# A scan over chunks by pairs of units, with the outputs' first half inside it and its second half behind it

## The chip, the cores and the metric

The kernel runs on one core of one Trainium2 chip. The metric is the device time of one execution in microseconds (us). The kernel before takes 3274.59 us, the median of three runs (3274.35 to 3277.1). The profile shows one further execution of 3282.24 us.

## The reference

The reference is a network of two layers over 2 sequences of 4096 tokens with 256 features. The change touches one part of layer 0, a gated delta rule with 16 heads of 16 features. Per head and token a 16 x 16 state is carried along the sequence:

```
state = alpha_t * state
stored = state @ k_t
state = state + outer(beta_t * (v_t - stored), k_t)
o_t = state @ q_t
out = o * rsqrt(mean(o * o) + 1e-6) * rms_w        # per head
x1 = x + ga * ((out * silu(x @ Wgate)) @ Wout)      # ga: a row of modulation
```

Everything behind x1 (a mixture of 32 experts, a windowed attention, a second mixture) is the same in both kernels.

## The kernel before

The recurrence is computed in chunks of 16 tokens. Three functions do layer 0's attention, one after the other, with a barrier between them: `build_delta_chunks` (L162), `build_state_scan` (L938) and `build_delta_outputs` (L1186).

`build_delta_chunks` prepares, for each chunk and head, rows that the other two need, and writes them to scratch memory: `vw` (v, w, k and q rows), `qkd` (products of queries and keys within a chunk) and `rows` (the projections, the gate among them).

`build_state_scan` runs over 32 tiles of 128 tokens per sequence, 8 chunks each, so 256 steps one behind the other, both sequences side by side (`b` is 0 and 1). The 16 heads are split in four units of 64 columns (`UNITS`, `WIDTH`). The state of a sequence is a 128 x 128 tile, block diagonal by heads (`block_mask`). A step has these parts, on four engines, each of which runs its instructions in the order written:

1. The read (L1073, TensorE): for each of two sequences and four units one product of the rows w and q (128 x 32, stationary) with the state (128 x 64, streamed), into 32 partitions of `read_ps`. Each fp32 product is two records of the trace, each with its weight load.
2. Solved (L1160, VectorE): `u_rows - read_ps`, one instruction per sequence. Its rows hold the solved values and the state's part of the outputs.
3. The decay (L1117, ScalarE): four instructions put `gamma * state` into `write_ps`; it may run as soon as the state is ready.
4. The write (L1082, TensorE): for each sequence and unit a product of the k rows (16 x 64, stationary) with solved (16 x 64), accumulated onto `write_ps`. It waits for the decay and for solved.
5. The masked state (L1165, VectorE), one instruction per sequence; the next step's read waits for it.

Between these stand the turns: in steps 1 to 4 of a tile, TensorE transposes (L1058) one half of the next tile's w or q rows between read and write, and another half behind the write; ScalarE and VectorE copy the turned rows (L1105, L1148). SP loads the next tiles' rows; POOL stores solved to scratch (`solved_u`, `solved_q`, 16 stores per tile) behind each tile (L1039).

`build_delta_outputs` then loads these products again, two tiles of 128 tokens at a time (32 rounds): ScalarE spreads `qkd` to blocks (L1356); TensorE's mix (L1311) multiplies the blocks with `solved_u`, head by head, four 32 x 32 products at a time, 256 records per round; VectorE adds `solved_q` (L1413), ScalarE squares, VectorE sums and inverts, ScalarE takes the root; VectorE multiplies by the norm and the gate (L1426, L1430), to which ScalarE has applied silu (L1372, with a change of its function table). TensorE turns the result (L1321, 4 records), ScalarE copies it (L1378), TensorE projects it with `Wout` (L1330, 8 records), and VectorE adds x (L1438). POOL loads the gate and x and stores x1; SP loads the rest. The stage behind it (`build_token_choice`) starts with SP's load at L1527.

Of the kernel before, what the change touches and what calls it, by code (L numbers as in the profile page):

```python
# [5 lines left out]
F32 = mybir.dt.float32  # L6
# [931 lines left out]
def build_state_scan(nc, d, gamma_last):  # L938

    N = TILE_CHUNKS  # L940
    with ExitStack() as ctx:
# [13 lines left out]
        turn_ps = [ps(f"turn_ps{i}", [P, HALVES, 2 * P]) for i in both]  # L955
        read_ps = [ps(f"read_ps{b}", [P, 512]) for b in range(BATCH)]
        write_ps = [ps(f"write_ps{b}", [P, HALVES, 512]) for b in range(BATCH)]
        consts, cleared = map(sem, ("consts", "cleared"))
        rows_in = [sem(f"rows_in{i}") for i in both]
        wq_in = [sem(f"wq_in{i}") for i in both]  # L960
        out_done = [sem.from_zero(f"out_done{i}") for i in both]
        turned, wq_low, wq_high, gammas_ready = map(sem, ("turned", "wq_low", "wq_high", "gammas_ready"))
# [6 lines left out]

        vw_v = d["vw"].rearrange("(b i p) f -> b i p f", b=BATCH, p=P)  # L970
        vw_c = d["vw"].rearrange("(b i c t) f -> b i t c f", b=BATCH, c=N, t=CHUNK)
        PAIR = BATCH_TILES // 2
# [5 lines left out]
        TURN_AT, COPY_AT, TAKE_AT = 1, 2, 7  # L978

        def rows_of(u):  # L980

            return slice(u * QUAD, u * QUAD + CHUNK)

        def side_of(u):

            return slice(u // HALVES * WIDTH, (u // HALVES + 1) * WIDTH)

        sem.start()
        with nc.Block() as block:
            @block.sync  # L990
            def _(sync):
                sync.dma_start(ident[:, :], d["ident"]).then_inc(consts, 16)
                sync.dma_start(block_mask[:, :], d["block_mask"]).then_inc(consts, 16)
                sync.wait_ge(cleared, at(4))
# [6 lines left out]
                def load(tile, i):  # L1001
                    for b in range(BATCH):
                        for u in range(UNITS):
                            sync.dma_start(k_rows[i][rows_of(u), b, :, :],
                                           vw_c[b, bass.ds(tile, 1), :, :, 2 * DIM + unit_column(u):2 * DIM + unit_column(u) + WIDTH].rearrange("a t c f -> (a t) c f")).then_inc(rows_in[i], 16)
                            sync.dma_start(u_rows[i][rows_of(u), b, :, :],
                                           vw_c[b, bass.ds(tile, 1), :, :, unit_column(u):unit_column(u) + WIDTH].rearrange("a t c f -> (a t) c f")).then_inc(rows_in[i], 16)

                def tile_pair(ii, left):
                    for i in both:  # L1010
                        tile = ii * 2 + i

# [4 lines left out]
                        if left > 2 + i:  # L1017
                            load(tile + 2, i)

                for i in both:  # L1020
# [7 lines left out]
                tile_pair(PAIR - 1, 2)  # L1028

            @block.gpsimd  # L1030
            def _(pool):
                def store(tile, i):
                    for b in range(BATCH):
                        pool.wait_ge(u_ready[b], at((tile + 1) * N))
                        for u in range(UNITS):
                            for a in range(2):
                                lines = slice(u * QUAD + a * CHUNK, u * QUAD + (a + 1) * CHUNK)
                                to = solved_v[a][b, bass.ds(tile, 1), :, :, unit_column(u):unit_column(u) + WIDTH].rearrange("a t c f -> (a t) c f")
                                pool.dma_start(to, solved[i][lines, b, :, :]).then_inc(out_done[i], 16)  # L1039

                with pool.Fori(0, PAIR) as ii:
                    for i in both:
                        store(ii * 2 + i, i)
                for i in both:
                    pool.wait_ge(out_done[i], PAIR * STORES)

            @block.tensor
            def _(pe):
                pe.wait_ge(consts, at(32))

                def turn(tile, i, pair, n, k):
# [3 lines left out]
                    if n >= 2 and k == 0:  # L1055
# [2147 lines left out]
```

## Time and profile before

| what | us |
|---|---|
| median of the runs | 3274.59 |
| profiled execution | 3282.24 |
| its span in the trace | 3280.6 |
| TensorE, products | 2459.2 busy, 75% of the span |
| VectorE | 2007.2 busy, 61% |
| ScalarE | 1330.2 busy, 41% |
| POOL | 975.2 busy, 30% |
| TensorE's clock, mean of the span | 0.786 of full speed |

Times in the rows are microseconds from the span's start. PE is TensorE's products, PEld its weight loads, which overlap the products; DVE is VectorE, ACT ScalarE, SPq the queue of DMAs that SyncE issues. Products are pipelined and their ends are modelled, so a busy PE is not a PE at its peak. In a timeline, like instructions that follow one another are one row (x16), and the bracket tells how long the engine was idle before and for whom. Granted clock 1.0 is 2.4 GHz, 0.5 is 1.2 GHz.

### The profile page before, as it was taken

The page shows a single profiled execution, that of the slowest core. Times are in us where ns is not written, and L with a number is a line of the kernel's source. Part 1 is how long each engine was busy: PE and PEld are TensorE (multiplying, and loading weights), DVE is VectorE, ACT ScalarE, POOL GpSimd, SP SyncE. Part 2 cuts the span into 40 slices and gives each one's busy share as a digit, 9 for nine tenths or more (in the row PEclk, how much of TensorE's full clock was granted, in tenths as well). Part 3 has the DMA queues.
Part 4 walks back from the last instruction along what each step waited for, and adds up shares of the span by engine and source line. Part 5 has one row for each costly group of instructions (what it writes and reads, how often), then busy time and mean ns, then how long its engine had stood idle before and what let it go on. Part 6 is the DMA issues. An engine that isn't in the chain of part 4 may idle for free. (4 is left out here: it accounts for less than half of the span.)

```text
span 3280.6 us, 107549 instructions
## 1 busy us (share of the span) xinstructions
PE 2459.2 (75%) x42112; PEld 1828.4 (56%) x42112; DVE 2007.2 (61%) x5362; ACT 1330.2 (41%) x3184; POOL 975.2 (30%) x1247
## 2 busy tenths in 40 slices
PE   7988886348888884664667488888887369999990
PEld 3555554335555553554343265555566269999980
DVE  3387987945666662454821377777776765555547
ACT  4766675225666663442500144444443002222223
POOL 1222232114555551111000222221221026666650
PEclk9999997555555555877867699999998579999995
DMA  3457787774444445655389312222221612222219
GB/s 130 164 196 265 252 323 266 262 260 101 106 102 100 104 88 154 201 184 176 131 335 391 100 68 85 93 93 84 89 93 63 234 37 85 89 83 83 51 34 310
DMA packets 349685, 497.36 MB, mean 152 GB/s; under 512 B 118780, under 2 KB 268559, under 8 KB 344808
## 3 DMA queue, kind: packets, MB, share of 16 engines
q1 hardware_dynamic: 258600, 272.99, 25.6%
q0 software_dynamic: 67584, 177.02, 16.7%
q10 hardware_dynamic: 23360, 45.69, 3.7%
q8 instruction: 61, 1.00, 0.1%
q14 instruction: 80, 0.66, 0.1%
HBM read 311.68 MB, written 190.46 MB: 153 GB/s over the span
## 5 line engine op out<-in xcount | busy, mean ns | idle before, releaser
L1117 ACT ACTIVATE ss_write_ps<-ss_state,ss_gammas 128x64 f32<-128x64 f32 x1024 | 263.3, 303 | 196.2 <-DVE ss_state L1165 196.2
L2884 PE MATMUL se_up_ps<-se_xT,se_w 128*128 128x128 f32 x2176 | 266.4, 276 | 0.0
L435 PE MATMUL dc_rows_ps<-dc_weights,dc_hT 128*128 128x512 f32 x512 | 260.9, 634 | 5.9 <-ACT dc_rows L581 5.6
L2892 PE MATMUL se_y_ps<-se_w,se_aT 128*128 128x256 f32 x1088 | 257.2, 379 | 0.0
L2884 PEld LDWEIGHTS se_up_ps<-se_xT,se_w 128*128 128x128 f32 x2176 | 255.1, 193 | 0.1
L2949 DVE COPY se_w<-mx_weights 128x2048 f32 x136 | 167.2, 1231 | 142.7 <-issue 130.2
L2847 POOL DMA_INDIRECT scratch_picked<-se_y,se_give x136 | 196.9, 1448 | 70.7 <-issue 55.0
L2841 POOL DMA_INDIRECT se_xs<-scratch_h,se_take x136 | 141.3, 1039 | 240.3 <-DVE se_take L2966 229.6
L1165 DVE TENSOR_TENSOR ss_state<-ss_write_ps,ss_block_mask 128x128 f32<-128x128 f32 x512 | 129.2, 291 | 135.2 <-PE ss_write_ps L1082 135.2
L1082 PE MATMUL ss_write_ps<-ss_solved,ss_k_rows 16*64 16x64 f32 x4096 | 180.4, 322 | 38.4 <-DVE ss_solved L1160 38.4
L1039 POOL DMA_DIRECT2D scratch_solved_u<-ss_solved x256 | 135.3, 529 | 246.1 <-DVE ss_solved L1160 179.5
L2892 PEld LDWEIGHTS se_y_ps<-se_w,se_aT 128*128 128x128 f32 x1088 | 196.4, 190 | 21.1
L1082 PEld LDWEIGHTS ss_write_ps<-ss_solved,ss_k_rows 16*64 16x64 f32 x4096 | 136.4, 208 | 94.1 <-ACT ss_write_ps L1117 62.0
L1073 PE MATMUL ss_read_ps<-ss_state,ss_wq 128*32 128x64 f32 x4096 | 167.8, 314 | 26.5 <-DVE ss_state L1165 25.8
L2395 POOL TENSOR_TENSOR wa_exps<-wa_exps,wa_nears 128x192 f32<-128x192 f32 x64 | 40.4, 632 | 453.0 <-ACT wa_one L2330 453.0
L2919 ACT COPY se_xT<-se_xt_ps 128x256 f32<-128x256 f32 x136 | 50.6, 372 | 281.3 <-PE se_xt_ps L2874 281.3
L2924 ACT ACTIVATE se_aT<-se_up_ps 128x512 f32<-128x512 f32 x136 | 81.2, 597 | 196.0 <-PE se_up_ps L2884 196.0
L1073 PEld LDWEIGHTS ss_read_ps<-ss_state,ss_wq 128*32 128x32 f32 x4096 | 105.0, 150 | 80.6 <-DVE ss_state L1165 77.1
L1160 DVE TENSOR_TENSOR ss_solved<-ss_u_rows,ss_read_ps 128x64 f32<-128x64 f32 x512 | 107.3, 220 | 60.3 <-PE ss_read_ps L1073 51.8
L1039 POOL DMA_DIRECT2D scratch_solved_q<-ss_solved x256 | 135.3, 529 | 14.1 <-issue 11.0
L2197 PE MATMUL wa_wide_ps<-wa_hT,wa_w_cols 128*128 128x512 f32 x256 | 137.1, 686 | 0.0
L435 PEld LDWEIGHTS dc_rows_ps<-dc_weights,dc_hT 128*128 128x128 f32 x512 | 92.2, 201 | 80.2 <-issue 66.5
(402 smaller groups left out, 5555.4 us busy)
## 6 DMA issues: line engine op xcount, KB each, us to landing
scratch_rows<-dc_rows POOLq DMA_DIRECT2D x64, 512.0 KB, 6.1
scratch_vw<-dc_out POOLq DMA_DIRECT2D x64, 512.0 KB, 5.9
ex_w<-in_w_all SPq DMA_DIRECT2D x32, 1024.0 KB, 19.9
dc_c_rows<-scratch_rows SPq DMA_DIRECT2D x64, 384.0 KB, 5.6
w_first<-in_w_all SPq DMA_DIRECT2D x24, 1024.0 KB, 19.2
ss_wq_rows<-scratch_vw SPq DMA_DIRECT2D x128, 128.0 KB, 2.3
scratch_picked<-wa_zeros ACTq DMA_DIRECT2D x32, 512.0 KB, 3.2
cb_y<-scratch_picked SPq DMA_DIRECT2D x32, 512.0 KB, 8.4
```

The lines of the kernel that those rows point to most:

```text
L435: mm = pe.matmul(to, hT[i][:, k, :], weights[:, k, columns], start=(k == 0), stop=(k == HALVES - 1), skip_group_check=True)
L1039: pool.dma_start(to, solved[i][lines, b, :, :]).then_inc(out_done[i], 16)
L1073: mm = pe.matmul(read_ps[b][u * QUAD:(u + 1) * QUAD, 0:WIDTH], wq[i][:, b, u, c, :], state[b][:, k, :], start=True, stop=True, skip_group_ ...
L1082: mm = pe.matmul(write_ps[b][side_of(u), k, 0:WIDTH], k_rows[i][rows_of(u), b, c, :], solved[i][rows_of(u), b, c, :], start=False, stop=Tr ...
L1117: ins = act.activation(write_ps[b][:, k, 0:WIDTH], state[b][:, k, :], ACT.Copy, scale=gammas[i][:, b, k, c:c + 1])
L1165: vec.tensor_tensor(state[b][:, :, :], write_ps[b][:, :, 0:WIDTH], block_mask[:, :].unsqueeze(1).broadcast_to([P, HALVES, WIDTH]), ALU.mul ...
L2197: mm = pe.matmul(bank[:, :], w_cols[:, which, k, m * P:(m + 1) * P], moving[:, k, 0:STEP], start=(k == 0), stop=(k == HALVES - 1))
L2841: pool.indirect_dma_start(xs[i % (2 * AHEAD)][:, :], None, d["h3"], bass.IndirectOffsetOnAxis(ap=take[i % (2 * AHEAD)][:, :], axis=0), bou ...
L2847: pool.indirect_dma_start(d["picked"], bass.IndirectOffsetOnAxis(ap=give[i][:, :], axis=0), y[i][:, :], None, bounds_check=PICKS * TOKENS ...
L2884: mm = pe.matmul(up_ps[i % 2][:, c * P:(c + 1) * P], w[i % (2 * AHEAD)][:, k * DFF + c * P:k * DFF + (c + 1) * P], xT[i % 2][:, k, :], sta ...
L2892: mm = pe.matmul(y_ps[i % 2][:, 0:DIM], aT[i % 2][:, c, :], w[i % (2 * AHEAD)][:, HALVES * DFF + c * DIM:HALVES * DFF + (c + 1) * DIM], st ...
L2949: vec.tensor_copy(w[i % (2 * AHEAD)][:, :], weights[:, bass.ds(expert, 1), :].rearrange("p a f -> p (a f)")).then_inc(w_ready, 1)
```

## The change

`build_state_scan` and `build_delta_outputs` become one function, `build_scan_and_outputs`, without a barrier in between.

The scan's products go by pairs of units. A read is two products per sequence, with 128 x 64 stationary, for two units at once; a write is two, with 64 x 128 stationary. The k rows lie in a tile twice as wide, with zeros where a unit has no part (cleared by POOL at the start). Turned rows have one buffer in PSUM in place of two; the first half of a turn stands behind the write of steps 0 to 3, the second behind the read of steps 1 to 4.

The outputs' first half moves into the scan, unit by unit (a unit `m` is tile `m` of both sequences). In tile `t`: SP loads the solved products of unit `t - 1` once its stores have landed; ScalarE makes the blocks of unit `t - 1` in steps 5 and 6; TensorE mixes unit `t - 2` in 14 pieces of 1 to 4 heads of 32 (`MIX_PIECES`, by step and by slot: slot 0 behind the read, slot 1 behind the write); VectorE adds in step 7; ScalarE squares unit `t - 3` in step 0 and takes the root in step 3, VectorE reduces in steps 1 and 2 and inverts in step 3; POOL multiplies by norm and gate, after its stores. The gate of all tokens (8 MB) is loaded in four parts and kept on chip; ScalarE applies silu in 16 instructions, one per step of tiles 0 and 1. The gated rows replace the gate in its tile.

Behind the scan stand, per unit, the turn of the gated rows, its copy, the projection and the add of x, with the mixes of the last two units and the norms of the last three between them. SP loads x and stores x1. The last tile's stores of one sequence go to SP's queue.

```diff
+    MIX_PIECES = {(0, 0): 3, (0, 1): 2, (1, 0): 1, (1, 1): 2, (2, 0): 1, (2, 1): 2, (3, 0): 1, (3, 1): 2, (4, 0): 1, (4, 1): 4, (5, 0): 3, (5, 1): 4, (6, 0): 3, (6, 1): 3}
+    MIX_SLOTS = {}
+    for slot, count in MIX_PIECES.items():
+        first = sum(MIX_PIECES[s] for s in MIX_SLOTS)
+        MIX_SLOTS[slot] = (first, first + count)
...
-        k_rows = [sb(f"k_rows{i}", [P, BATCH, N, WIDTH]) for i in both]
+        k_rows = [sb(f"k_rows{i}", [P, BATCH, N, HALVES * WIDTH]) for i in both]
...
-        wq = [sb(f"wq{i}", [P, BATCH, UNITS, N, 2 * CHUNK]) for i in both]
+        wq = [sb(f"wq{i}", [P, BATCH, HALVES, N, 2, 2 * CHUNK]) for i in both]
...
-                sync.wait_ge(cleared, at(4))
+                sync.dma_start(parity[:, :], d["parity"]).then_inc(parity_in, 16)
+                sync.wait_ge(cleared, at(6))
...
+                def load_solved(m, i):
+
+                    if not first_unit(m, 2):
+                        sync.wait_ge(mixed, at(m - 1))
+                        sync.sem_inc(going_on, 1)
+                        sync.wait_ge(summed, at(m - 1))
+                        sync.sem_inc(going_on, 1)
+                    sync.dma_start(u[i][:, :, :], unit_tiles(d["solved_u"], m)).then_inc(u_in[i], 16)
+                    sync.dma_start(read[i][:, :, :], unit_tiles(d["solved_q"], m)).then_inc(read_in[i], 16)
...
                 def tile_pair(ii, left):
                     for i in both:
                         tile = ii * 2 + i
-
+                        if has_unit(tile, 1):
+                            sync.wait_ge(out_done[1 - i], (ii + i) * STORES)
+                            sync.sem_inc(going_on, 1)
+                            load_solved(tile - 1, 1 - i)
...
                 for i in both:
                     load_wq(i, i)
                     load(i, i)
+                load_gate(0)
+                load_qkd(0, 0)
                 sync.wait_ge(turned, at(SETS))
                 load_wq(2, 0)
-                with sync.Fori(0, PAIR - 2) as ii:
+                for j in range(1, 4):
+                    load_gate(j)
...
+                def multiply(m, i):
+                    heads = o[i][:, :, :].rearrange("p n (h e) -> p (n h) e", e=HEAD)
+                    pool.wait_ge(rms_ready, at(m + 1))
+                    pool.tensor_tensor(heads, heads, spread(rms[:, :], HEAD), ALU.mult).then_inc(scaled, 1)
+                    pool.wait_ge(scaled, at(m + 1))
+                    gated = gate[:, bass.ds(m, 1), :, :].rearrange("p a n f -> p (a n) f")
+                    pool.tensor_tensor(gated, o[i][:, :, :], gated, ALU.mult).then_inc(o_ready, 1)
+
+                def tile_pair(ii, last=False):
                     for i in both:
-                        store(ii * 2 + i, i)
+                        tile = ii * 2 + i
+                        pool.wait_ge(u_ready[0], at((tile + 1) * N))
+                        store_solved(pool, tile, i, 0, out_done[i])
+                        if not (last and i == 1):
+                            pool.wait_ge(u_ready[1], at((tile + 1) * N))
+                            store_solved(pool, tile, i, 1, out_done[i])
+                        if has_unit(tile, 2):
+                            multiply(tile - 2, i)
+
...
-                    if n >= 2 and k == 0:
-                        pe.wait_ge(wq_low, at(tile * SETS + n - 1))
-                        pe.wait_ge(wq_high, at(tile * SETS + n - 1))
-                    mm = pe.transpose(turn_ps[n % 2][:, k, 0:P], wq_rows[i][:, n // 2, n % 2, k * P:(k + 1) * P], ident[:, :])
+                    if n >= 1 and k == 0:
+                        pe.wait_ge(wq_low, at(tile * SETS + n))
+                        pe.wait_ge(wq_high, at(tile * SETS + n))
+                    mm = pe.transpose(turn_ps[:, k, 0:P], wq_rows[i][:, n // 2, n % 2, k * P:(k + 1) * P], ident[:, :])
                     if k == HALVES - 1:
...
+                def mix(m, i, ii, first, end):
+
+                    if first == 0:
+                        pe.wait_ge(u_in[i], at(ii * 16))
+                        pe.wait_ge(blocks_ready, at(m + 1))
+                        pe.wait_ge(summed, at(m))
+                        pe.sem_inc(begun, 1)
+                    for nh in range(first, end):
+                        n, h = divmod(nh, HEADS)
+                        for j in range(4):
+                            tokens = slice(32 * j, 32 * j + 32)
+                            mm = pe.matmul(row_ps[tokens, n, h * HEAD:(h + 1) * HEAD], blocks[i][tokens, n, h, :, :].rearrange("p c t -> p (c t)"),
+                                           u[i][tokens, n, h * HEAD:(h + 1) * HEAD], start=True, stop=True, skip_group_check=True)
+                    if end == BATCH * HEADS:
+                        mm.then_inc(mixed, 1)
...
+                def outputs_part(tile, i, ii, c, slot):
+
+                    if (c, slot) in MIX_SLOTS and has_unit(tile, 2):
+                        mix(tile - 2, i, ii, *MIX_SLOTS[c, slot])
...
                         for c in range(N):
-                            turning = TURN_AT <= c < TURN_AT + SETS and (more or i == 0)
+                            turning = more or i == 0
                             for b in range(BATCH):
                                 pe.wait_ge(state_ready[b], at(tile * N + c + 1))
-                                for u in range(UNITS):
-                                    k = u % HALVES
-                                    mm = pe.matmul(read_ps[b][u * QUAD:(u + 1) * QUAD, 0:WIDTH], wq[i][:, b, u, c, :], state[b][:, k, :], start=True, stop=True, skip_group_check=True)
+                                for k in range(HALVES):
+                                    mm = pe.matmul(read_ps[b][pair_of(k), 0:WIDTH], wq[i][:, b, k, c, :, :].rearrange("p s t -> p (s t)"), state[b][:, k, :], start=True, stop=True, skip_group_check=True)
                                 mm.then_inc(state_read[b], 1)
-                            if turning:
-                                turn(tile + 1, 1 - i, ii + i, c - TURN_AT, 0)
+                            if turning and 1 <= c <= SETS:
+                                turn(tile + 1, 1 - i, ii + i, c - 1, 1)
+                            outputs_part(tile, i, ii, c, 0)
                             for b in range(BATCH):
                                 pe.wait_ge(decay_ready[b], at(tile * N + c + 1))
                                 pe.wait_ge(u_ready[b], at(tile * N + c + 1))
-                                for u in range(UNITS):
-                                    k = u % HALVES
-                                    mm = pe.matmul(write_ps[b][side_of(u), k, 0:WIDTH], k_rows[i][rows_of(u), b, c, :], solved[i][rows_of(u), b, c, :], start=False, stop=True, skip_group_check=True)
+                                for k in range(HALVES):
+                                    mm = pe.matmul(write_ps[b][:, k, 0:WIDTH], k_rows[i][pair_of(k), b, c, :], solved[i][pair_of(k), b, c, :], start=False, stop=True, skip_group_check=True)
                                 mm.then_inc(state_written[b], 1)
-                            if turning:
-                                turn(tile + 1, 1 - i, ii + i, c - TURN_AT, 1)
...
+                turn_o(0)
+                for m in range(BATCH_TILES):
+                    if m in MIX_LAST:
+                        mix(BATCH_TILES - 2 + MIX_LAST.index(m), MIX_LAST.index(m), PAIR, 0, BATCH * HEADS)
+                    if m + 1 < BATCH_TILES:
+                        turn_o(m + 1)
+                    project(m)
...
+                def silu(e):
+                    if e % 4 == 0:
+                        act.wait_ge(gate_in[e // 4], at(16 * BATCH))
+                    act.activation(gate[:, 2 * e:2 * e + 2, :, :], gate[:, 2 * e:2 * e + 2, :, :], ACT.Silu).then_inc(silued, 1)
+
+                def outputs_part(tile, i, ii, c):
+
+                    if c == 0 and has_unit(tile, 3):
+                        square(tile - 3, 1 - i)
+                    if c == 3 and has_unit(tile, 3):
+                        root(tile - 3)
+                    if c in (5, 6) and has_unit(tile, 1):
+                        make_block(tile - 1, 1 - i, ii + i, c - 5)
+                    if isinstance(tile, int) and tile < 2:
+                        silu(tile * N + c)
...
+                def outputs_part(tile, i, ii, c, slot):
+
+                    if (c, slot) in ((1, 1), (2, 1)) and has_unit(tile, 3):
+                        reduce(tile - 3, c - 1)
+                        if c == 2:
+                            variances(tile - 3)
+                    if (c, slot) == (3, 1) and has_unit(tile, 3):
+                        invert(tile - 3)
+                    if c == 7 and has_unit(tile, 2):
+                        add(tile - 2, i, ii, slot)
```

## Rows read from the trace of the kernel before

**Rows 1.** from the page's 40 slices: granted TensorE clock in tenths
```profile
PEclk9999997555555555877867699999998579999995
```

**Rows 2.** table of stretches: us, busy (count) of five engines, clock, DMA share, GB/s
```profile
740.00:1236.00 496.00, 431.55 (x8423) 285.94 (x8424) 297.96 (x1208) 299.85 (x1144) 262.19 (x496) 0.50 0.43 99
...
1256.00:1531.00 275.00, 174.26 (x8576) 150.70 (x8576) 124.83 (x228) 117.62 (x184) 30.71 (x40) 0.76 0.58 184
```

**Rows 3.** groups of the scan, 740 to 1236 us
```profile
L1039 POOL DMA_DIRECT2D scratch_solved_u<-ss_solved x248 | 131.1, 529 | 240.4 <-DVE ss_solved L1160 174.5 <-issue 44.3
```

**Rows 4.** timeline of a plain scan step: start, length, engine, line [idle before]
```profile
1004.15 0.41 PEld L1073 LDWEIGHTS ss_read_ps<-ss_state,ss_wq 128*32 128x32 f32 x16 [0.38 <-DVE ss_state L1165]
...
1004.66 0.44 DVE L1160 TENSOR_TENSOR ss_solved<-ss_u_rows,ss_read_ps 128x64 f32<-128x64 f32 x2 [0.35 <-PE ss_read_ps L1073]
1004.99 0.55 PEld L1082 LDWEIGHTS ss_write_ps<-ss_solved,ss_k_rows 16*64 16x64 f32 x16 [0.43 <-ACT ss_write_ps L1117]
...
1005.58 0.51 DVE L1165 TENSOR_TENSOR ss_state<-ss_write_ps,ss_block_mask 128x128 f32<-128x128 f32 x2 [0.18 <-PE ss_write_ps L1082]
...
1005.92 0.41 PEld L1073 LDWEIGHTS ss_read_ps<-ss_state,ss_wq 128*32 128x32 f32 x16 [0.38 <-DVE ss_state L1165]
```

**Rows 5.** timeline of TensorE's loads in scan steps with two turns
```profile
994.33 0.42 PEld L1073 LDWEIGHTS ss_read_ps<-ss_state,ss_wq 128*32 128x32 f32 x16 [0.22 <-DVE ss_state L1165]
994.92 0.18 PEld L1058 LDWEIGHTS ss_turn_ps<-ss_ident,ss_wq_rows 128*128 128x128 f32 x1 [0.17 <-issue]
995.33 0.52 PEld L1082 LDWEIGHTS ss_write_ps<-ss_solved,ss_k_rows 16*64 16x64 f32 x16 [0.23 <-issue]
995.96 0.18 PEld L1058 LDWEIGHTS ss_turn_ps<-ss_ident,ss_wq_rows 128*128 128x128 f32 x1
996.37 0.42 PEld L1073 LDWEIGHTS ss_read_ps<-ss_state,ss_wq 128*32 128x32 f32 x16 [0.22 <-DVE ss_state L1165]
```

**Rows 6.** timeline, loads 128 columns wide that prime the state
```profile
732.68 1.78 PEld L1091 LDWEIGHTS ss_write_ps<-ss_state,ss_ident 128*128 128x128 f32 x8 [19.55 <-issue]
```

**Rows 7.** timeline of PE, shape change and mixes at the low clock
```profile
1284.81 1.11 PE L1321 MATMUL do_tr_ps<-do_ident,do_o 128*128 128x128 f32 x4
1285.85 0.41 PE L1311 MATMUL do_mix_ps<-do_u,do_blocks 32*32 32x16 f32 x15
...
1468.07 3.61 PE L1311 MATMUL do_mix_ps<-do_u,do_blocks 32*32 32x16 f32 x256
```

**Rows 8.** timeline of PE, mix, turn and projection at both clocks
```profile
1404.34 2.49 PE L1311 MATMUL do_mix_ps<-do_u,do_blocks 32*32 32x16 f32 x256
...
1406.78 0.65 PE L1321 MATMUL do_tr_ps<-do_ident,do_o 128*128 128x128 f32 x4
...
1407.27 1.89 PE L1330 MATMUL do_y_ps<-do_w_gated,do_oT 128*128 128x256 f32 x8
...
1464.52 3.62 PE L1330 MATMUL do_y_ps<-do_w_gated,do_oT 128*128 128x256 f32 x8
```

**Rows 9.** DMA issues of the outputs stage: KB each, us to landing
```profile
do_gate<-scratch_rows POOLq DMA_DIRECT2D x8, 1024.0 KB, 8.9
do_u<-scratch_solved_u SPq DMA_DIRECT2D x32, 256.0 KB, 4.5
```

**Rows 10.** DMA issues of the scan
```profile
scratch_solved_u<-ss_solved POOLq DMA_DIRECT2D x248, 32.0 KB, 2.1
```

**Rows 11.** timeline of SP's queue, last load of tile 1
```profile
751.68 0.43 SPq L1006 DMA_DIRECT2D ss_u_rows<-scratch_vw  x1
```

**Rows 12.** timeline, first solved, last state, last add of x, next stage
```profile
743.44 0.35 DVE L1160 TENSOR_TENSOR ss_solved<-ss_u_rows,ss_read_ps 128x64 f32<-128x64 f32 x2 [4.59 <-DMA ss_u_rows<-scratch_vw]
...
1236.15 0.51 DVE L1165 TENSOR_TENSOR ss_state<-ss_write_ps,ss_block_mask 128x128 f32<-128x128 f32 x2 [0.48 <-PE ss_write_ps L1082]
...
1529.35 0.69 DVE L1438 TENSOR_TENSOR do_x<-do_x,do_y_ps 128x512 f32<-128x512 f32 x1 [1.04 <-PE do_y_ps L1330]
...
1538.69 0.34 SPq L1527 DMA_DIRECT2D tc_x<-scratch_x  x1
```

More of the change, by code:

```diff
@@ new lines, in load_gate, with store_x @@
+                def load_gate(j):
+                    eight = slice(j * BATCH_TILES // 4, (j + 1) * BATCH_TILES // 4)
+                    for b in range(BATCH):
+                        sync.dma_start(gate[:, eight, b, :], d["rows"].rearrange("(b i p) f -> b p i f", b=BATCH, p=P)[b, :, eight, 3 * DIM:4 * DIM]).then_inc(gate_in[j], 16)
+                def store_x(m):
+                    sync.wait_ge(x_ready, at(m + 1))
+                    sync.dma_start(unit_tiles(d["x1"], m), x[m % XS][:, :, :]).then_inc(x_out[m % XS], 16)
@@ L1018, in tile_pair @@
                             load(tile + 2, i)
+                        if left > 1 + i:
+                            load_qkd(tile + 1, 1 - i)
                 for i in both:
@@ L1026, in _ @@
+                for b in range(BATCH):
+                    sync.dma_start(ga[:, b, :], mod_row(d, 0, b * GROUPS_PER_BATCH, MOD_GA)).then_inc(weights_in, 16)
+                tile_pair(0, 6)
+                tile_pair(1, 6)
+                with sync.Fori(2, PAIR - 2) as ii:
                     tile_pair(ii, 6)
                 tile_pair(PAIR - 2, 4)
-                tile_pair(PAIR - 1, 2)
+                sync.wait_ge(out_done[1], (PAIR - 1) * STORES)
+                load_solved(BATCH_TILES - 3, 1)
@@ L1030, in _ @@
+                sync.wait_ge(out_done[1], PAIR * STORES - STORES // 2)
+                load_solved(BATCH_TILES - 1, 1)
+                for m in range(BATCH_TILES):
+                    store_x(m)
+                    if m + XS - 2 < BATCH_TILES:
+                        load_x(m + XS - 2)
+                for i in range(XS):
+                    sync.wait_ge(x_out[i], at((BATCH_TILES - i + XS - 1) // XS * 16))
             @block.gpsimd
             def _(pool):
-                def store(tile, i):
-                    for b in range(BATCH):
-                        pool.wait_ge(u_ready[b], at((tile + 1) * N))
-                        for u in range(UNITS):
[L1036 to L1039, printed above, removed]
@@ new lines, in square, with root @@
+                def square(m, i):
+                    act.wait_ge(summed, at(m + 1))
+                    if not first_unit(m, 1):
+                        act.wait_ge(var_ready, at(m))
+                    act.activation(squares[:, :, :], o[i][:, :, :], ACT.Square).then_inc(squared, 1)
+                def root(m):
+                    act.wait_ge(var_ready, at(m + 1))
+                    if not first_unit(m, 1):
+                        act.wait_ge(rms_ready, at(m))
+                    act.activation(roots[:, :], var[:, :], ACT.Sqrt).then_inc(rooted, 1)
@@ L1166, in tile_pair @@
                                                   block_mask[:, :].unsqueeze(1).broadcast_to([P, HALVES, WIDTH]), ALU.mult).then_inc(state_ready[b], 1)
[L1167 to L1168 removed]
+                            outputs_part(tile, i, ii, c, 1)
                 take_gammas(0, 0, 0)
@@ L1173, in _ @@
                 tile_pair(0, more=True)
-                with vec.Fori(1, PAIR - 1) as ii:
+                gate_weights()
+                tile_pair(1, more=True)
+                with vec.Fori(2, PAIR - 1) as ii:
                     tile_pair(ii, more=True)
                 tile_pair(PAIR - 1, more=False)
+                for m in range(BATCH_TILES):
+                    if m in NORM_LAST:
+                        n = NORM_LAST.index(m)
+                        reduce(BATCH_TILES - 3 + n, 0)
+                        reduce(BATCH_TILES - 3 + n, 1)
+                        variances(BATCH_TILES - 3 + n)
+                        invert(BATCH_TILES - 3 + n)
+                        if n < BATCH:
+                            for half in range(BATCH):
+                                add(BATCH_TILES - 2 + n, n, PAIR, half)
+                    add_x(m)
 BATCH_TILES = SEQ // P
```

451 lines of the change are left out of this document (189 added, 262 removed).

## The prediction

> **What bounds the kernel now.** I read the page's 40 slices first, then a table of stretches, the groups of the scan, and single steps of the scan in order of time. The slices show the granted clock at 5 tenths, its lower level (1.2 GHz), all through the scan (slices 10 to 15) and 7 to 8 behind it [rows 1]. The table gives the scan 496 us at 0.50, with TensorE shown busy in 431.55 of them, and the outputs stage 275 us at a mean of 0.76 [rows 2]. The scan's 256 steps form one chain, since each step needs the state of the last. A plain step takes 1.77 us [rows 4]: the read's first load at 1004.15, solved on DVE at 1004.66 (0.51 later), solved to the write's first load 0.33, write to masked state 0.59, state to the next read 0.34. Sixteen products of the read cost 0.42 of TensorE's loads, that is four rounds of 0.105 in four quarters of the array, side by side. TensorE is also a bound in its own right where it changes shape: in a step with two turns the first loads stand at 994.33, 994.92, 995.33, 995.96 and 996.37 [rows 5], so read 0.59, turn 0.41, write 0.63, turn 0.41, one behind the other, 2.04 in all. The next shape's load starts only when the last product of the old shape is nearly out: a turn that ends at 1284.81 + 1.11 = 1285.92 is followed by a mix at 1285.85, 0.07 before that [rows 7]. So what is put "into the gaps" on TensorE pays its own length plus a way out, and the gaps of a plain step are 0.25 after the read and 0.30 after the write [rows 4, 5], less than one turn.
>
> **What the edit does to a step.** *The read* goes from four products 32 columns wide to two 64 wide. Each half of the array still streams 64 columns twice per batch, so it is still four rounds; only the first load is longer (the write's present loads are 64 wide, and it needs 0.63 to the read's 0.59): 0.62 on TensorE, 0.55 to solved. Half the instructions, no gain.
> *The write* goes from 16 x 64 to 64 x 128, two row halves side by side. Its stationary operand is now 128 columns wide. The only loads of that width with 64 streamed columns are the eight that prime the state, 1.78 us [rows 6], 0.21 each (the first aside), where the present write, which streams the same 64 columns as the read, has four rounds of 0.11. So four rounds of 0.21 are 0.85, plus the 0.20 that 0.63 holds beside its rounds: 1.05 on TensorE. The first batch's state comes 0.18 later (two rounds of 0.21 in place of two of 0.11, less a trifle for fewer instructions): 0.77 in place of 0.59. From below this could be 0 (0.11 a round, as the present write), from above the two row halves one behind the other, eight rounds. I take 0.21, as its row is the same width, streams and clock.
> The page of the Trainium skill "TensorE: Matmul & The Clock Gate", section "LDWEIGHTS (loading the stationary operand)", lets a load take its columns over 1.2 GHz whatever its rows, 107 ns for 128: by that price the write would stay at 0.63 and the sum would come to the first rival's; the row above shows double that for these fp32 loads, and I follow the row.
> *A plain step* so becomes 0.55 + 0.33 + 0.77 + 0.34 = 1.99; a write starts at the earliest 0.88 after its read, a read 1.11 after its write.
> *A turn* stays at 0.41. *A mix piece*: 256 products take 3.61 at the low clock, 64 rounds of four, 0.054 each; fifteen of a burst take 0.41, less 0.07 to the next load 0.34 [rows 7]. That is two heads; another head is two rounds, 0.11. Pieces of 1, 2, 3, 4 heads: 0.23, 0.34, 0.45, 0.56.
> Now the eight steps of a tile, at the low clock, to the write's start and from there to the next read:
> step 0: the second batch's read trails 0.43 (two wide rounds), 0.83 + 0.45 = 1.28; then 1.05 + 0.41 + 0.34 = 1.80: 3.08.
> steps 1 to 3: 0.62 + 0.41 + 0.23 = 1.26; 1.80: 3.06 each.
> step 4: 1.26; 1.05 + 0.56 = 1.61: 2.87.
> step 5: 0.62 + 0.45 = 1.07; 1.61: 2.68. Step 6: 1.07; 1.50: 2.57. Step 7 has no piece: 1.99.
> A tile is 22.4 us, where 493.2 / 32 = 15.4 now. The other engines have room in it: the turn's copies, reduction, variance, adds, square and roots fall in waits for TensorE that are now 0.4 to 1 us longer; POOL's 16 stores at about 0.58 (0.53 busy [rows 3] and the moves) are 9.4, plus two multiplies. If that cover went, what is late next is the load of a unit's products behind its stores: 9.4, 2.1 for the last store [rows 10] and 4.5 for the load [rows 9] make 16 of the 22 us. On SP the new wait for those stores stands ahead of the tile's own 20 loads; they are needed a whole tile later, and 20 x 0.47 is 9.4.
> 29 tiles carry both turns and pieces: 29 x 22.4 = 649.6. Tiles 0 and 1 have turns alone, 2.35 + 3 x 2.49 + 2.14 + 6.0 = 18.0 each. Tile 31 has pieces and no turns, 19.3. Sum 704.9.
> *The gate's first eighth.* ACT takes the first silu behind the decays of step 0, and waits there for 2 MB that SP issues behind forty loads, the last of which is at 751.68 now [rows 11]. With 0.9 to issue the two and 8.9 to land [rows 9] that is about 762. The second step's decays are queued behind it on ACT; TensorE's write and everything after wait for these. They would start 1.2 after the first solved (743.44 [rows 12]), 744.7: a stall of 17 (13 if the bytes come at the best rate, 24 if with other loads). One us more for silu beside decays in tiles 0 and 1. I set 18.
> The scan from its first solved (743.44) to the last state (1236.15 + 0.51) is 493.2; it becomes 723: **+230**.
>
> **What goes.** From the last state to the last add of x (1529.35 + 0.69 = 1530.04 [rows 12]) there are 293.4 us: store drain, barrier, refill, sixteen times two mixes, norms, turns, projections. In their place stands a tail of turns and projections alone. At the high clock a turn of four starts 0.49 before its eight projections, and these take 1.89 [rows 8], of which the next group hides some 0.2: 2.2 per unit, 32 x 2.2 = 70. It starts at the low clock (a projection 3.62): 3.5 more. Two whole mixes, 3.6 and 2.5: 6. Three norm chains for the last units: 1.5 each, 4.5. One for the first turn and copy. 85. ACT's copy and DVE's add lie beside the projections. The x loads and stores are 512 KB in 2.2 us, 238 GB/s; the stage now moves 184 at a share of 0.58 [rows 2], so 0.75 would do. If only 184 came, a unit would take 2.85, 21 more. 293.4 to 85: **-208**. The last store is half as large, and POOL has nothing left to drain: of the 8.65 from the last add to the next stage's first load (1538.69) some 2.5 go, an estimate: **-2.5**.
> Sum: 230 - 208 - 2.5 = **+19** on the profiled execution, 3282.24 (span 3280.6): 3301. The median of the runs shown, 3274.59, lies 7.65 below that execution: **3293**.
>
> **Rivals.**
> *1. The wide load hides (faster).* The weights of one row half load while the other streams, so rounds stay at 0.11: write 0.63, plain step 1.81. Seven steps lose 0.42 and step 7 0.18, 3.1 per tile, 90 in all: 3203. For it: the present write's four quarters load beside one another. Against it: the priming loads [rows 6] could have hidden under streaming too, and did not. It decides from 0.19 a round: there the sum is zero.
> *2. The clock rises in the scan (faster).* At 2.4 GHz a mix falls from 3.61 to 2.49 and a projection to half [rows 8]; a tile would then be held by the stores and loads, 16: 32 x 16 + 18 = 530, 193 less, 3100. For it: TensorE gets a quarter more products. Against it: 0.50 for all 496 us with 431.55 shown busy [rows 2], and in the outputs stage a projection at 1464.52 with a mix behind it at 1468.07, without a pause, were both at the low clock [rows 7, 8]; the change adds waits for loads and shapes, in which nothing streams. The same page of the Trainium skill, section "What's actually happening", has sustained activity release the clock; by that rule this rival would come about, which rows 2 do not bear out.
> *3. The row halves go one behind the other (slower).* Eight rounds of 0.21: 0.85 more in seven steps and 0.43 in one, 6.4 per tile, 190: 3480. Against it: 16-row products on different rows run side by side now [rows 5].
> *4. The pieces stall the scan.* A mix whose unit has not landed blocks TensorE's queue, the write behind it and so the chain. It needs loads 6 us later than worked out [rows 9, 10]; 2 us a tile would be 58: 3350. The 6 us of room speak against it.
>
> **How the numbers follow.** My forecast 0.67, rival 1 0.14, rival 2 0.09, rival 3 0.05, rival 4 0.05. The forecast's own range is 3255 to 3335 (0.15 us a step either way is 35 us; the tail from -7 to +21; the gate's wait -4 to +6). To leave out no more than 0.2 it is stretched down to rival 1: 3200 to 3345. 0.2% is 6.5 us, about what can be told from no change. Within the forecast's case 0.50 is slower, 0.08 the same, 0.09 faster. With the rivals: faster 0.09 + 0.14 + 0.09 = 0.32, same 0.08, slower 0.50 + 0.05 + 0.05 = 0.60.
>
> **What would show it.** The scan's clock at 0.50; steps of 3.06 with two turns and two pieces and of 1.99 at a tile's end; the write's eight loads 0.21 apart per row half; about 17 us without a step behind the first state; a scan of 723 us and 85 from its last state to the last add. The forecast is wrong if a tile takes under 21.5 us, and its reason falls if write rounds are at 0.11 or the scan's clock at 1.0.

## The result, and the profile after

The changed kernel took 3371.3 us (median of 4 runs; before 3275.9 in the same series): a ratio of 1.0291, 95% interval 1.0273 to 1.0309. Slower was forecast, at 3293, but the time lies outside the range of 3200 to 3345. The profiled execution took 3369.0 (span 3367.4), 87 more than that of before; the working had +19.

The slices of the page, to set beside [rows 1]: the clock is at its lower level through the scan, as forecast.

```profile
PEclk9999996555555555558777689999999589999995
```

The table of stretches (from, to and length in us, then busy time and count of PE, PEld, DVE, ACT and POOL, granted clock, DMA share, GB/s), scan and tail, to set beside [rows 2]:

```profile
744.17:1524.83 780.66, 698.62 (x12016) 559.52 (x12016) 374.41 (x1390) 383.23 (x1282) 331.04 (x557) 0.50 0.42 109
1524.83:1617.92 93.09, 83.13 (x896) 71.72 (x896) 27.43 (x50) 21.82 (x40) 9.86 (x12) 0.89 0.59 178
```

So the scan grew by 287 us (493.2 to 780.7) where 230 was forecast, and what follows it fell by 200 (293.4 to 93.1) where 208 was. The two misses, 57 and 8, are 65 of the 68 us by which the profiled execution missed the 3301 of the working; the rest lies ahead of the scan and behind the last add.

First a step that went as worked out: TensorE's loads in a step with two turns and two pieces, to set beside [rows 5].

```profile
953.09 0.51 PEld L1263 LDWEIGHTS ss_read_ps<-ss_state,ss_wq 128*64 128x64 f32 x8
...
953.71 0.18 PEld L1208 LDWEIGHTS ss_turn_ps<-ss_ident,ss_wq_rows 128*128 128x128 f32 x1
...
954.12 0.20 PEld L1223 LDWEIGHTS ss_row_ps<-ss_u,ss_blocks 32*32 32x32 f32 x8 [0.23 <-issue]
...
954.35 0.93 PEld L1272 LDWEIGHTS ss_write_ps<-ss_solved,ss_k_rows 64*128 64x128 f32 x8
...
955.40 0.18 PEld L1208 LDWEIGHTS ss_turn_ps<-ss_ident,ss_wq_rows 128*128 128x128 f32 x1
...
955.80 0.30 PEld L1223 LDWEIGHTS ss_row_ps<-ss_u,ss_blocks 32*32 32x32 f32 x16 [0.22 <-issue]
...
956.15 0.51 PEld L1263 LDWEIGHTS ss_read_ps<-ss_state,ss_wq 128*64 128x64 f32 x8
```

From start to start: read 0.62, turn 0.41, piece 0.23, write 1.05, turn 0.40, piece 0.35; 3.06 from read to read, each within 0.01 of its term. The eight wide loads of a write take 0.93, about 0.21 for each of four rounds.

Now a step that did not: the first of tile 6, in time.

```profile
886.84 0.72 DVE L1484 TENSOR_TENSOR ss_state<-ss_write_ps,ss_block_mask 128x128 f32<-128x128 f32 x2 [0.33 <-PE ss_write_ps L1272]
...
890.60 0.51 PEld L1263 LDWEIGHTS ss_read_ps<-ss_state,ss_wq 128*64 128x64 f32 x8 [3.56 <-issue]
...
891.23 0.30 PEld L1223 LDWEIGHTS ss_row_ps<-ss_u,ss_blocks 32*32 32x32 f32 x14
...
893.99 0.28 PEld L1223 LDWEIGHTS ss_row_ps<-ss_u,ss_blocks 32*32 32x32 f32 x10 [2.46 <-issue]
...
894.31 0.93 PEld L1272 LDWEIGHTS ss_write_ps<-ss_solved,ss_k_rows 64*128 64x128 f32 x8
```

The state of the first sequence is ready at 887.1 (the row holds both), and the read starts 3.5 us later; then the piece breaks off after 14 records for 2.5 more. Both idle times end by "issue": nothing that the profile shows was waited for. From state to state the step takes 8.2 us in place of 2.5. Ten tiles from 6 to 28 begin so, all of them even: there a pass of TensorE's loop (two tiles) begins. The view of waits of TensorE over the scan (line waited at, what ended the wait, us in total, times, longest) sums them:

```profile
PE ss_read_ps L1263 <- issue: 31.7, 10, 3.4
PE ss_row_ps L1223 <- issue: 25.0, 16, 2.8
PE ss_write_ps L1272 <- ACT ss_write_ps L1365: 14.5, 3, 13.6
```

31.7 + 25.0 = 56.7 us, nearly all of the scan's miss; 55.4 of them stand in those ten first steps, 5.5 in each. Over the same stretch the DMA view has the queue that brings code:

```profile
q8 instruction: 111, 1.82, 1.0%
```

111 blocks of 16 KB, some of them in each of these passes. In each of the ten first steps one block starts to move 2.7 to 3.1 us before the read goes on, and another 2.2 to 3.1 us before the piece does. In before the same queue moved 3 blocks from 800 to 1230 us:

```profile
q8 instruction: 3, 0.05, 0.0%
```

My theory: a pass of TensorE's loop no longer stays on chip. It holds 400 products where before held 272, and after the jump back (the return to the loop's first instruction) its first instructions must be fetched again. The rival, with the forecast's fourth in mind: a unit's products or rows come late.

### The profile page after: what moved, and what is told of

Its sections match the earlier page's. It is cut to its first block and busy times, and to the rows that moved or that the text cites. A ratio compares the mean times of both kernels' runs of the same rounds, so it can differ in the third digit from the quotient of the medians.

```text
span 3367.4 us, 99550 instructions
## 1 busy us (share of the span) xinstructions
PE 2628.4 (78%) x38016; PEld 2014.1 (60%) x38016; DVE 1985.6 (59%) x5362; ACT 1320.0 (39%) x3178; POOL 1019.6 (30%) x1265
## 5 line engine op out<-in xcount | busy, mean ns | idle before, releaser
L1272 PE MATMUL ss_write_ps<-ss_solved,ss_k_rows 64*128 64x64 f32 x2048 | 286.5, 431 | 23.3 <-ACT ss_write_ps L1365 14.5
L1484 DVE TENSOR_TENSOR ss_state<-ss_write_ps,ss_block_mask 128x128 f32<-128x128 f32 x512 | 149.4, 292 | 215.0 <-PE ss_write_ps L1272 180.9
L1272 PEld LDWEIGHTS ss_write_ps<-ss_solved,ss_k_rows 64*128 64x128 f32 x2048 | 239.7, 318 | 39.2 <-issue 15.5
L2913 POOL DMA_INDIRECT scratch_picked<-se_y,se_give x136 | 198.5, 1460 | 70.6 <-issue 54.0
L1223 PE MATMUL ss_row_ps<-ss_u,ss_blocks 32*32 32x16 f32 x8192 | 194.2, 212 | 32.8 <-issue 32.2
L1223 PEld LDWEIGHTS ss_row_ps<-ss_u,ss_blocks 32*32 32x32 f32 x8192 | 148.0, 143 | 109.6 <-issue 89.3
L1263 PE MATMUL ss_read_ps<-ss_state,ss_wq 128*64 128x64 f32 x2048 | 183.2, 329 | 32.5 <-issue 31.7
L1263 PEld LDWEIGHTS ss_read_ps<-ss_state,ss_wq 128*64 128x64 f32 x2048 | 132.4, 214 | 51.5 <-issue 36.3
```

Source lines behind the costliest of these rows:

```text
L1223: mm = pe.matmul(row_ps[tokens, n, h * HEAD:(h + 1) * HEAD], blocks[i][tokens, n, h, :, :].rearrange("p c t -> p (c t)"), u[i][tokens, n, ...
L1263: mm = pe.matmul(read_ps[b][pair_of(k), 0:WIDTH], wq[i][:, b, k, c, :, :].rearrange("p s t -> p (s t)"), state[b][:, k, :], start=True, st ...
L1272: mm = pe.matmul(write_ps[b][:, k, 0:WIDTH], k_rows[i][pair_of(k), b, c, :], solved[i][pair_of(k), b, c, :], start=False, stop=True, skip_ ...
L1484: vec.tensor_tensor(state[b][:, :, :], write_ps[b][:, :, 0:WIDTH], block_mask[:, :].unsqueeze(1).broadcast_to([P, HALVES, WIDTH]), ALU.mul ...
L2913: pool.indirect_dma_start(d["picked"], bass.IndirectOffsetOnAxis(ap=give[i][:, :], axis=0), y[i][:, :], None, bounds_check=PICKS * TOKENS ...
```

## Experiments

**e1: no jump.** TensorE's loop over tile pairs written out.

```
-                with pe.Fori(2, PAIR - 1) as ii:
+                for ii in range(2, PAIR - 1):
                     tile_pair(ii, more=True)
```

> The changed kernel with TensorE's scan written out straight (its loop over tile pairs replaced by the same 13 bodies one behind the other); all else unchanged. Theory (code): in the changed kernel 10 of the 13 passes of TensorE's loop begin with a first step of about 8.0 us in place of 2.5, in which TensorE waits for nothing but its own instructions while its instruction queue fetches 16 KB blocks; without the jump back no such step is left: scan 779 to about 723 us, total down by about 55, near 3316 (1.012 of before). Rival (loads): the long first steps come from the unit's products or rows not yet on chip; then writing the code out changes nothing, 3371.

3306.5 us, 1.0091 of before (1.0074 to 1.0108), 65 less than the changed kernel. The scan alone is 56 shorter; nearly all of the other 9 lie in stages that this edit leaves as they are. TensorE's waits in the scan behind the wait for the gate, whole:

```profile
PE ss_write_ps L1272 <- DVE ss_solved L1476: 7.3, 31, 1.2
PE ss_write_ps L1272 <- ACT ss_write_ps L1365: 0.9, 2, 0.5
```

No wait for issue is left, no first step over 2.7 from tile 3 on, and the scan takes 724.4 us (723 forecast). Code is still fetched (93 blocks from 800 to 1460), but in a straight line it comes in time. Loads and stores are untouched, so the rival falls.

**e4: a long pass in the kernel before.** Nothing of the change, only four tiles to a pass.

```
-                with pe.Fori(0, PAIR - 1) as ii:
-                    tile_pair(ii, more=True)
+                with pe.Fori(0, PAIR // 2 - 1) as iii:
+                    tile_pair(iii * 2, more=True)
+                    tile_pair(iii * 2 + 1, more=True)
+                tile_pair(PAIR - 2, more=True)
```

> The kernel before with TensorE's scan loop over four tiles in place of two (7 passes, the last four tiles behind it); instructions and their order unchanged. Theory (code): what makes a pass begin late is a body too long to stay on chip; this one has 544 products where before has 272 and the changed kernel 400. Each of 6 returns then costs some 3 to 6 us: 18 to 36 slower, near 3300, with first steps of 5 to 8 us at every fourth tile and code fetches all through the scan. Rival (pieces or loads): nothing of the change is in it, so 3276 as before.

3294.8, 1.0047 (1.0031 to 1.0064). The scan went from 493.2 to 513.5, with six first steps of 5.0 to 5.6 in place of 1.9. Its waits and its code queue over the scan:

```profile
PE ss_read_ps L1073 <- issue: 22.0, 6, 4.0
...
q8 instruction: 77, 1.26, 1.0%
```

Six returns, six waits. The same instructions in the same order are slower only because the pass is longer: neither pieces, pairs nor loads are needed for it.

**e5: a short pass in the changed kernel.** The loop stays, the pieces go: this kernel leaves out the products of units 0 to 29, and VectorE adds the units' loaded rows in their place.

```
-                        mix(tile - 2, i, ii, *MIX_SLOTS[c, slot])
+                        if (c, slot) == (0, 0):
+                            ...  # the same waits
+                        if (c, slot) == (6, 1):
+                            pe.sem_inc(mixed, 1)
```

> The changed kernel without the chunk products of units 0 to 29 in the scan (30 x 128 products left out; in their place the unit's rows are added, with the same waits and signals); TensorE's loop stays a loop, of 144 products a pass in place of 400. Theory (code): a short body stays on chip, so the long first steps are gone although the loop is still there; steps are 2.49 with two turns and 1.97 without, a tile 18.0, the scan 592 with the gate's wait in it, total near 3180. Rival (loads or the jump itself): ten first steps of about 8 stay, 3235. Either way the pieces' price is 22.5 - 18.0 = 4.5 us per tile.

3180.8 (3180 expected), ratio 0.9695. 144 products to a pass: 9 blocks of code in the whole scan, no long first step, 594.9 us for the scan. So it isn't the jump as such. Against e1 the pieces cost (724.4 - 594.9) / 30 = 4.3 us a unit.

**e3: narrow writes again,** on top of e1.

```
-                                for k in range(HALVES):
-                                    mm = pe.matmul(write_ps[b][:, k, 0:WIDTH], k_rows[i][pair_of(k), b, c, :], solved[i][pair_of(k), b, c, :], ...
+                                for u_ in range(UNITS):
+                                    k = u_ % HALVES
+                                    mm = pe.matmul(write_ps[b][side_of(u_), k, 0:WIDTH], k_rows[i][rows_of(u_), b, c, side_of(u_)], solved[i][rows_of(u_), b, c, :], ...
```

> As the straight one, and the write as 16 x 64 products again, four per sequence and step in place of two of 64 x 128; reads stay in pairs. Theory: a round of the wide write costs 0.21 us of TensorE where the narrow one costs 0.11; steps with turns and pieces fall from 3.06 to 2.64, the plain one from 1.97 to 1.80, a tile by 3.1, the scan by 99: total near 3216 (0.982 of before), though TensorE has 64 products more per tile. Rival: the wide load costs nothing beside the row halves' streams and fewer instructions help; then it is no faster than the straight one, 3316, or slower.

3214.9, 0.9814 (0.9797 to 0.9831): 91.6 under e1, and faster than both kernels. A write in its timeline:

```profile
1002.19 0.52 PEld L1273 LDWEIGHTS ss_write_ps<-ss_solved,ss_k_rows 16*64 16x64 f32 x16
...
1002.82 0.52 PEld L1223 LDWEIGHTS ss_row_ps<-ss_u,ss_blocks 32*32 32x32 f32 x32
```

Sixteen loads in 0.52 where eight wide ones took 0.93, 0.63 to the next shape where it was 1.05; steps of 2.65 for 3.06. The forecast's first rival, that a wide load hides, is out.

**e6: pairs alone in the kernel before.** Reads and writes by pairs, k padded, nothing merged.

```
-                                for u in range(UNITS):
-                                    k = u % HALVES
-                                    mm = pe.matmul(write_ps[b][side_of(u), k, 0:WIDTH], k_rows[i][rows_of(u), b, c, :], solved[i][rows_of(u), b, c, :], ...
+                                for k in range(HALVES):
+                                    mm = pe.matmul(write_ps[b][:, k, 0:WIDTH], k_rows[i][pair_of(k), b, c, :], solved[i][pair_of(k), b, c, :], ...
```

> The kernel before with reads and writes by pairs of units (128 x 64 and 64 x 128 stationary operands, two products per sequence in place of four, rows of k padded with zeros) and nothing else of the change. Theory: the wide write costs 0.21 a round, so a plain step takes 1.97 in place of 1.77 and one with two turns 2.49 in place of 2.05; a tile 17.9 for 15.4, the scan 573 for 493, total up by 80, near 3356 (1.024). Rival: half as many products are no dearer and the loss is all in the merging: 3276 or a little less.

3368.9, 1.0266 (1.0249 to 1.0283): 89 more than before, nearly all that the change loses. Steps with two turns are 2.49 and plain ones 1.97, as expected. The scan takes 590.1 where 573 was expected: the two steps behind the turns are 2.34 and 2.31, which I had taken for plain ones. That is 0.71 a tile, 22 us; the first step with turns, 2.33 in place of 2.49, gives back 5.

**e10: narrow writes with the loop.** The changed kernel with e3's writes; TensorE's loop stays, 464 products to a pass.

> The changed kernel with the narrow writes and TensorE's loop left as a loop: 464 products a pass in place of 400. Theory (code): the body is longer still, so every pass, or nearly every one of 13, begins with first steps some 5 us long, 55 to 70 in all: near 3275 (1.000 of before), all of what the narrow writes give back lost to the jump. Rival: the stalls belong to the wide products, so none are left: 3215 as with the code written out.

3297.3, 1.0062 (1.0043 to 1.0082): 82 over e3, more than expected. Waits and code queue over the scan:

```profile
PE ss_read_ps L1263 <- issue: 44.5, 12, 3.9
PE ss_row_ps L1223 <- issue: 39.4, 28, 2.5
...
q8 instruction: 133, 2.18, 1.4%
```

All twelve returns of the 13 passes stall now, for 6.1 us on average (73.2 of the 83.9), and last steps of a pass as well (2.2 to 4.1 in place of 2.0). So the stalls go with the length of the pass, not with wide products.

**e2, e7, e9: the gate's 8 MB.** The changed kernel's ScalarE waits for the gate's first quarter where the forecast had it, and TensorE for its decay:

```profile
761.07 1.06 ACT L1343 ACTIVATE ss_gate<-ss_gate 128x1024 f32<-128x1024 f32 x1 [16.60 <-DMA ss_gate<-scratch_rows]
...
762.62 0.98 PEld L1272 LDWEIGHTS ss_write_ps<-ss_solved,ss_k_rows 64*128 64x128 f32 x8 [13.85 <-ACT ss_write_ps L1365]
```

Three runs moved it: silu two tiles later (e2); that on e3 with the loads on GpSimd's queue and the tail's two mixes in three parts each (e7); and e7 with these loads held back to the first solved rows (e9).

```
-                    if isinstance(tile, int) and tile < 2:
-                        silu(tile * N + c)
+                    if isinstance(tile, int) and 2 <= tile < 4:
+                        silu((tile - 2) * N + c)
...
+                pool.wait_ge(u_ready[0], at(1))        # e9 alone
+                for j in range(4):
+                    load_gate(j)                       # e7, e9: pool.dma_start
```

(Not shown: GpSimd's waits that go with the move, and the tail's mixes in parts.)

> The changed kernel with the 16 silu of the gate moved from tiles 0 and 1 to tiles 2 and 3, and GpSimd waiting for the first of them ahead of tile 2 and for all ahead of tile 4. Theory: the second step of the scan, 18.1 us, is ScalarE's wait for the gate's first quarter standing ahead of the decays; it falls to 2.5, total down by 15 to 16, near 3356. Rival: the gate's 8 MB slow the loads of the first tiles, so the wait turns up elsewhere in tiles 0 to 3 and less than 5 us is gained. The long first steps of loop passes stay as they are, 10 or so.

> The straight kernel with narrow writes (3215), and also: the gate's loads on GpSimd's queue in place of SP's, its silu in tiles 2 and 3, and the two mixes behind the scan in three parts each, between turns and projections. Theory: the wait of 16 us in the first tile goes, and it does not come back in tile 2 as it did when SP still issued the gate's loads ahead of the tiles' own; and TensorE no longer runs out of instructions in the tail's mixes (two waits of 3.5 us). Together 16 to 24 less, near 3193. Rival: the first tiles wait for the 8 MB whatever queue they are on, so 8 or less is gained.

> As e7_units_gate_tail (3215), with GpSimd's gate loads held back until the first solved rows of the scan, so that they stand behind the first two tiles' loads. In e7 the first solved rows came at 762.3 in place of 744 to 746: the 16 us of the gate had moved ahead of the scan. Theory: 8 MB then land beside tiles 0 to 2, where only the loads of a tile further on run; the first solved is back at 743 to 746, no step of the first tiles is over 4, total near 3197 (0.976 of before). Rival: the wait moves once more, into tiles 1 to 3 as rows that come late, and the total stays at 3211 to 3215.

e2 took 3366.2 (1.0277, 1.0244 to 1.031), e7 3215.3 (0.9799, 0.9782 to 0.9815), e9 3219.1 (0.9817, 0.9798 to 0.9836): each time the rival. The wait only moves. In e2's first tiles TensorE waits for a unit's products, whose load stands behind the gate's on SP (the last six of these hold SP from 754.9 to 771.5):

```profile
PE ss_row_ps L1225 <- DMA ss_u<-scratch_solved_u: 10.3, 1, 10.3
```

in e7 VectorE waits for the first tile's rows, so that the first solved comes at 762.3,

```profile
DVE ss_solved L1481 <- DMA ss_u_rows<-scratch_vw: 13.6, 1, 13.6
```

and in e9 for those of the second tile:

```profile
DVE ss_solved L1482 <- DMA ss_u_rows<-scratch_vw: 16.4, 2, 14.9
```

Smaller parts, spread over many tiles, were not tried. The other edit of e7 did what it should. The tail's waits for issue, first in the changed kernel, then in e7:

```profile
PE ss_row_ps L1223 <- issue: 7.2, 3, 3.7
```

```profile
PE ss_row_ps L1225 <- issue: 0.7, 1, 0.7
```

In e3, from which e7 starts, they were 5.4; its tail went from 88.4 to 84.9.

**e8: six long pieces** in place of fourteen short ones.

```
-    MIX_PIECES = {(0, 0): 3, (0, 1): 2, (1, 0): 1, (1, 1): 2, ...
+    MIX_PIECES = {(0, 0): 5, (4, 1): 5, (5, 0): 6, (5, 1): 5, (6, 0): 6, (6, 1): 5}
```

> As e7_units_gate_tail, and the 32 heads of a unit's chunk products in six pieces of 5 or 6, in the six gaps of a tile that hold no turn, in place of fourteen of 1 to 4. Theory: a piece pays 0.12 us for the change of shape beside 0.11 per head, and a gap without a turn hides 0.25 to 0.30 of it: 32 x 0.11 + 6 x 0.12 - 6 x 0.27 = 2.6 us per tile where the pieces now cost 19.2 - 15.4 = 3.8; 30 tiles by 1.1 are 34, near 3160. Rival: only the pieces' total length counts, so no change from e7.

3215.0, 0.98 (0.9783 to 0.9816): no change from e7. Part of the gain was there (steps 1 to 3 went from 2.65 to 2.09), and was given back in steps 5 to 7, some of them at 3 to 4.3 us. One place is this, from the waits of the scan:

```profile
PE ss_row_ps L1225 <- issue: 11.4, 18, 1.3
```

Even written out, pieces of 5 and 6 heads one behind the other can outrun the code; how much of the loss that is, beside later adds and longer unhidden pieces, was not taken apart.

## Why the prediction was wrong

| term | forecast | changed kernel | code written out (e1) |
|---|---|---|---|
| step with two turns and pieces | 3.06 | 3.06 | 3.06 |
| plain step | 1.99 | 1.97 | 1.97 |
| a tile without a late return | 22.4 | 22.6 | 22.5 |
| wait for the gate | 17 | 16.6 | 16.0 |
| waits for code in the scan | none | 56.7 | none |
| scan | 723 | 780.7 | 724.4 |
| tail, per unit | 2.2 | 2.17 | 2.17 |
| tail | 85 | 93.1 | 91.9 |
| last add to the next stage | 6.2 | 5.7 | 5.7 |

**The step that failed** is "29 tiles carry both turns and pieces: 29 x 22.4". It took all tiles to be alike, and looked for room on DVE, ACT, POOL and SP alone: TensorE's own supply of instructions has no term. Ten returns pay 5.5 us each; with short waits beside them that is 56.7. Nor were TensorE's products counted: rival 2 speaks of "a quarter more products", but a pass holds 400 for 272, 47% more. The same omission is in the tail: "Two whole mixes, 3.6 and 2.5: 6" left out 7.2 us in which these mixes wait for issue, most of the 8.

**Right:** the price of a wide load, 0.21 from the priming loads, and with it the write at 1.05 and all eight steps (from read to read within 0.05 us in e1); a clock of 0.50; the gate's wait in place and size; a projection group at 2.2. The Trainium skill's page "TensorE: Matmul & The Clock Gate", section "LDWEIGHTS (loading the stationary operand)", has a load take its columns over 1.2 GHz, 107 ns for 128; these fp32 loads take 0.21 us, and the sum by 107 ns would have been lower still by about 90 us. Rivals 1 to 3 fall with the table. Rival 4 came near in size (58 us) by another cause: it had the pieces stall for loads, and e1 leaves the loads as they are.

**What was there to be read.** The kernel before shows both halves of it, in views that the forecast did not draw on. In its scan the code queue is silent (above), so its loop stays on chip: 272 products may stay, and nothing in the trace says that of 400. And in its outputs stage, where the mixes run, TensorE's waits are these:

```profile
PE do_mix_ps L1311 <- issue: 25.2, 9, 4.8
...
q8 instruction: 13, 0.21, 0.3%
```

Nine times a mix waits, up to 4.8 us, and each of these waits ends 2.3 to 2.7 us after a block of code starts to move. All nine stand where code runs for the first time: in the two mixes ahead of the stage's loops and in the first pass of each of its two loops. The later passes, also of 272 products, have none. So small products could outrun their code, and a loop's later passes were free only as long as it stayed on chip: moving mixes into a loop was a reason to ask how long a pass becomes.

The Trainium skill has the rule, in "Runtime: NRT & Kernel Launch", section "Instruction fetch mechanics": code comes in blocks of 16 KiB, and a taken branch whose target isn't in the current window of two pages forces a fetch before execution goes on. The trace agrees on the blocks and on the stall: 111 blocks of 16 KB, and all but 1.3 of the 56.7 us at returns. It differs on how much is kept. The same section of the Trainium skill gives TensorE's buffer as 128 KiB; if all of that stayed, the changed pass would have fitted. By an estimate it is about 104 KB (e1 fetches 1.52 MB over 29.4 tiles, 52 KB each), and 10 of its 12 returns were late. Before's pass, some 71 KB by the same measure (272 products for 400), is longer than two blocks and came back without a fetch. The measurement decides. Why two returns, at tiles 10 and 16, were not late is open: around the first of them no block at all was fetched, from 985 to 1031 us.

**The change in parts**, by medians of one series each: pairs +89 (e6), or 92 by taking the wide write out again (e3 against e1); the loop's length +65 (56 in the scan itself); and all the rest, the outputs moved into the scan's gaps, -63 (e3 against before). With narrow writes, and with TensorE's code written out (e3), the change is 1.9% faster than before.

## What to carry to other kernels

Before work is moved into a loop, count what each engine's pass will hold, and look in the profile of before whether its code queue is silent in that loop and where TensorE waits for issue: small products use up code fast (a mix is 512 instructions, weight loads among them, in 2.5 to 3.6 us). Halving the number of products gains nothing when each load is twice as wide, if the loads and not the count are what TensorE spends its time on. And a wait for bytes that all must come through the same few microseconds moves with every reordering; it went only from one engine to another in three runs.

## What the runs showed of the hardware that I had not expected

TensorE's loop of 272 products (two fp32 passes each) ran from what was on chip; of 400, 10 of 12 returns waited some 5.5 us; of 464, all 12, some 6.1; of 544 (before's products), 6 of 6, some 3.7. Where between 272 and 400 it begins was not tried. Straight code kept up in e1's scan, and fell behind in dense runs of small products: 3 waits of up to 3.7 us in the tail's two whole mixes of 512 instructions each, 0.7 in all when each was cut in three, and 11.4 among the long pieces of e8.
